# A recommender's output layer: half of its sum moved from TensorE to VectorE, and its matmul behind the second Gram

### Which function is being tuned?

```python
e = jnp.stack([tbl_0[ids[:, 0]], ..., tbl_25[ids[:, 25]]], axis=1)
combined = jnp.concatenate([dense_output[:, None, :], e], axis=1)      # 2048 x 27 x 128
interactions = jnp.einsum('bfd,bgd->bfg', combined, combined)
z = jnp.concatenate([dense_output, interactions[:, iu, ju]], axis=1)   # iu, ju: upper triangle
h = jnp.concatenate([z, dense_output], axis=1)
h = jnp.maximum(h @ W_top1 + b_top1, 0.0)    # 607 x 512
h = jnp.maximum(h @ W_top2 + b_top2, 0.0)    # 512 x 256
y = h @ W_top3                               # 256 x 1
```

### What was edited?

VectorE multiplies each half of `hidden2` (128 x 256) by its column of the output weights and adds the two, with `row_number`'s unused PSUM columns for the first product; TensorE sums the result over the partitions with one matmul against a column of ones. That matmul stands behind the second Gram; the second half of layer 2 stands behind the remaining transposes. ScalarE runs the two ReLUs apart and copies `y` behind the Gram's blocks; SyncE's store of the second but last result stands behind the last shift transfers.

```diff
+        ones = sbuf("ones", [128, 1], f32)
+        first_products = row_number[:, 256:256 + PAIR]
+        products = hidden2[:, 0, :]
 ...
 SyncE, last pair:
             for c in range(SHIFTS):
                 place, source = packed_rows(c, 0, 1)
                 sp.dma_start(place, source).then_inc(z_half_shifted[0], 16)
-            store_y((last - 1) * PAIR, last)
             sp.wait_ge(gram_copied[0], 2 * GBANKS * PAIRS)
             sp.wait_ge(gram_copied[1], 2 * GBANKS * PAIRS)
             for c in range(SHIFTS - POOL_SHIFTS):
                 place, source = packed_rows(c, 1, 2)
                 sp.dma_start(place, source).then_inc(z_half_shifted[1], 16)
+            store_y((last - 1) * PAIR, last)
             store_y(last * PAIR, PAIRS + 1)
 ...
 VectorE:
+            dve.memset(ones[:, :], 1.0).then_inc(cleared, 1)
 ...
+            def multiply_outputs(n, width=PAIR):
+                dve.wait_ge(h2_ready, M2 * n + 1)
+                dve.tensor_scalar(first_products[:, 0:width], hidden2[:, 0, 0:width], w3s[:, 0:1], None,
+                                  ALU.mult).then_inc(first_products_made, 1)
+                dve.wait_ge(h2_ready, M2 * (n + 1))
+                dve.wait_ge(first_products_made, n + 1)
+                dve.scalar_tensor_tensor(products[:, 0:width], hidden2[:, 1, 0:width], w3s[:, 1:2],
+                                         first_products[:, 0:width], ALU.mult, ALU.add).then_inc(products_made, 1)
             def step(s, first, last):
                 copy_blocks(s, 0, first)
                 if not last:
                     for k in range(ONEHOT_SLOTS):
                         make_onehot(s + 1, k, False)
+                if not first:
+                    multiply_outputs(s - 1)
                 copy_blocks(s, 1, first)
 ...
             over_pairs(dve, step)
+            for u in range(2):
+                multiply_outputs(PAIRS - 1 + u, TILE)
 ScalarE:
             def relu2(s, halves=range(M2), n=PAIR, bank=x_bank[::-1]):
                 for m in halves:
                     act.wait_ge(h2_summed, M2 * s + m + 1)
+                    if m == 0 and not (isinstance(s, int) and s == 0):
+                        act.wait_ge(y_summed, s)
 ...
                 copy_transposes(s, 1, range(2))
                 if not first:
-                    relu2(s - 1)
+                    relu2(s - 1, range(1))
                 copy_transposes(s, 1, range(2, NGRP))
                 if not first:
+                    relu2(s - 1, range(1, M2))
+                copy_blocks(s, 1, first)
+                if not first:
                     copy_y(s - 1)
-                copy_blocks(s, 1, first)
                 if not last:
                     fill_features(s + 1)
 TensorE:
             def layer3(n, width=PAIR, out=None):
                 if out is None:
                     out = x_bank[1][0:1, 0:width]
-                    pe.wait_ge(h2_ready, M2 * (n + 1))
-                for k in range(M2):
-                    pe.wait_ge(h2_ready, M2 * n + k + 1)
-                    last_mm = pe.matmul(out, w3s[:, k:k + 1], hidden2[:, k, 0:width],
-                                        start=k == 0, stop=k == M2 - 1)
-                last_mm.then_inc(y_summed, 1)
+                pe.wait_ge(products_made, n + 1)
+                pe.matmul(out, ones[:, :], products[:, 0:width], start=True, stop=True).then_inc(y_summed, 1)
 ...
                 transpose_rows(s, 1, range(2))
                 if not first:
                     layer2(s - 1, 0)
+                transpose_rows(s, 1, range(2, NGRP))
+                if not first:
                     layer2(s - 1, 1)
-                transpose_rows(s, 1, range(2, NGRP))
+                multiply_features(s, 1, first)
                 if not first:
                     layer3(s - 1)
-                multiply_features(s, 1, first)
                 if last:
                     return
```

More of the change, by code:

```diff
@@ L157, in build @@
         h2_ready = sem("h2_ready")
+        first_products_made = sem("first_products_made")
+        products_made = sem("products_made")
         y_summed = sem("y_summed")
@@ L578, in step @@
                     layer2(s - 1, 0)
-                    layer2(s - 1, 1)
                 transpose_rows(s, 1, range(2, NGRP))
                 if not first:
+                    layer2(s - 1, 1)
+                multiply_features(s, 1, first)
+                if not first:
                     layer3(s - 1)
-                multiply_features(s, 1, first)
                 if last:
@@ L593, in step @@
                     pe.wait_ge(tail_weights_loaded, 64)
-            pe.wait_ge(cleared, 2)
+            pe.wait_ge(cleared, 3)
             fill_features(0, True)
```

### What does the profiler show before the change?

How to read it: one execution, slowest core, us unless ns; L and a number is a source line. 1 busy time by engine, 2 the same in 40 slices (tenths; PEclk the granted TensorE clock), 3 DMA queues, 4 the chain that set the end, 5 groups by cost and what they waited for, 6 DMA issues and landing times.

```text
span 397.4 us, 9874 instructions
## 1 busy us (share of the span) xinstructions
PE 349.0 (88%) x4036; PEld 324.7 (82%) x4036; DVE 233.3 (59%) x213; ACT 168.7 (42%) x361; POOL 263.1 (66%) x278
## 2 busy tenths in 40 slices
PE   0267357669999999999999999999999999999996
PEld 0267357569988998899988998899989988999895
DVE  3577352678564774579275939394848665782020
ACT  1123144523445344454545444544463455345542
POOL 5787777376777777777777777777777777740010
PEclk9995758889999999999999999999999999999999
DMA  5447777224432325232522351235224332310010
GB/s 185 159 157 205 191 196 229 75 58 92 106 116 54 89 68 163 52 74 67 170 53 67 78 172 53 61 84 165 60 53 91 99 126 53 83 48 2 18 23 3
DMA packets 15395, 38.70 MB, mean 97 GB/s; under 512 B 5968, under 2 KB 7484, under 8 KB 14225
## 3 DMA queue, kind: packets, MB, share of 16 engines
q0 software_dynamic: 8768, 17.85, 18.2%
q1 hardware_dynamic: 6609, 20.60, 17.0%
HBM read 35.34 MB, written 0.01 MB: 89 GB/s over the span
## 4 chain that ended last, share of the span: by engine, by line
PE 77%; DMA 10%; SPq 9%; DVE 3%; issue 1%; ACT 1%; DVEq 0%
PE x_bank L466 34%; PE g_bank L505 15%; PE x_bank L537 9%; PE t_bank L480 7%; DMA blocks<-tbl 6%; PE x_bank L552 6%; PE x_bank L525 3%; DMA b2s<-b 3%; SPq L215 2%; SPq L218 2%; DVE onehot L306 2%; PE x_bank L562 2%; SPq L217 1%; SPq L263 1%; PE g_bank L537 1%; SPq L219 1%
## 5 line engine op out<-in xcount | busy, mean ns | idle before, releaser
L277 POOL DMA_INDIRECT rows<-tbl,index x272 | 261.6, 962 | 92.0 <-issue 80.8
L466 PE MATMUL x_bank<-onehot,table_hi 125*128 125x256 f32 x624 | 163.3, 299 | 35.2 <-DVE table_lo L298 34.0
L306 DVE TENSOR_TENSOR onehot<-ids,row_number 125x2048 fp32r<-125x2048 int32 (+1 forms) x72 | 173.0, 2459 | 14.4 <-PE x_bank L466 11.1
L466 PE MATMUL x_bank<-onehot,table_lo 125*128 125x256 f32 x624 | 159.2, 293 | 0.0
L466 PEld LDWEIGHTS x_bank<-onehot,table_hi 125*128 125x128 f32 x624 | 125.8, 202 | 37.4 <-issue 36.9
L466 PEld LDWEIGHTS x_bank<-onehot,table_lo 125*128 125x128 f32 x624 | 126.0, 202 | 0.0
L320 DVE COPY blocks<-g_bank 26x208 f32<-26x208 f32 x128 | 46.6, 364 | 99.9 <-PE g_bank L505 91.1
L404 ACT ACTIVATE features<-x_bank 128x256 f32<-128x256 f32 x72 | 45.5, 632 | 89.2 <-PE x_bank L466 86.3
L505 PEld LDWEIGHTS g_bank<-features 128*58 128x58 f32 x2048 | 59.7, 136 | 16.7 <-issue 8.5
L505 PE MATMUL g_bank<-features 128*58 128x52 f32 x2048 | 63.2, 220 | 9.0 <-DVE blocks L320 3.4
L371 ACT ACTIVATE blocks<-g_bank 26x208 f32<-26x208 f32 x128 | 43.2, 338 | 31.3 <-PE g_bank L505 25.6
(11 more groups left out here) (28 smaller groups left out, 79.4 us busy)
## 6 DMA issues: line engine op xcount, KB each, us to landing
ids<-ids_onehot SPq DMA_DIRECT2D x8, 1152.0 KB
rows<-tbl,index POOLq DMA_INDIRECT x272
blocks<-tbl SPq DMA_DIRECT2D x6, 500.0 KB
blocks<-tbl SPq DMA_DIRECT2D x3, 625.0 KB
dense<-dense_t SPq DMA_DIRECT2D x1, 1024.0 KB, 31.9
w1z<-w_pairs SPq DMA_DIRECT2D x1, 756.0 KB
z<-blocks SPq DMA_DIRECT2D x7, 78.0 KB
hidden<-w_dense SPq DMA_DIRECT2D x1, 512.0 KB, 26.4
```

The lines of the kernel that those rows point to most:

```text
L277: pool.indirect_dma_start(out=rows[u][:, n, :], out_offset=None, in_=tables[GATHER_FIELDS[n]], in_offset=bass.IndirectOffsetOnAxis(ap=inde ...
L306: dve.tensor_tensor(onehot[k % ONEHOT_SLOTS][0:KROWS, :, :], ids[0:KROWS, PAIR * k:PAIR * (k + 1)].unsqueeze(1).broadcast_to([KROWS, KTS[k ...
L466: last_mm = pe.matmul(x_bank[k % 2][:, 0:PAIR], table[0:KROWS, kt, :], onehot[k % ONEHOT_SLOTS][0:KROWS, kt, :], start=kt + part == 0, sto ...
```

### How fast was the old version?

| | |
|---|---|
| time, median of 3 (lowest to highest) | 397.53 us (397.32 to 399.44) |
| the profiled execution's own time | 399.17 us |
| its span | 397.4 us |
| TensorE busy (matmuls) | 349.0 us, 88% |
| VectorE / ScalarE / GpSimd busy | 233.3 us, 59% / 168.7 us, 42% / 263.1 us, 66% |
| from 180 to 220 us: TensorE / VectorE / ScalarE / GpSimd busy | 39.90 / 25.56 / 18.94 / 30.25 us of 40 |
| granted TensorE clock from 140 to 380 us | 1.00 |
| output layer on TensorE (L562), in 32 + 4 recorded matmuls | 7.9 + 0.6 us |

### Faster or slower?

The kernel now needs 1.0% less time.

| | before | changed |
|---|---|---|
| time, median of 6 (lowest to highest) | 397.73 us (397.22 to 399.44) | 394.29 us (392.18 to 395.45) |
| ratio, 95% interval | 1 | 0.990 [0.9867, 0.9933] |
| span of the profiled execution | 397.4 us | 392.2 us |
| its first ReLU of layer 2 at | 122.46 us | 121.46 us |
| from there to the same ReLU of the last step, six steps on | 250.99 us | 247.68 us |

What follows compares the result with a forecast made beforehand. TensorE, busy 39.90 of 40 us in the loop, was taken as the bound. Gains of 3.1 us in six steps and 0.95 in the last, minus 0.4 at the end, sum to 3.65 us: 393.9 us predicted, range 392.6 to 395.9.

Steps and rivals of the forecast that it cites:

- The loop: Six loop steps: Gram about 1.1 us earlier, output matmul 0.45 behind it, up to 0.1 waiting for VectorE; 3.1 us gained.
- The start of the Gram: Second Gram of a loop step: starts about 1.1 us earlier, as ScalarE's transpose copies end before it.
- the matmul behind it: Output matmul behind the second Gram in a loop step: two passes remain, costing TensorE 0.45 us.
- VectorE's term: Loop step: VectorE's second operation, estimated at 0.42 us, may hold the third Gram bank up to 0.1 us.
- The last step: Last step: output matmul lies off the path, which goes through the copies and shift transfers; about 0.95 us gained.
- The very end: Kernel's end: VectorE's sum, about 0.3 us plus a handover, between last ReLU and last matmul; 0.4 us lost.
- The sum: Whole kernel: the gains of loop and last step less the loss at the end, 3.65 us.
- The way to the other side: Two Gram banks of each step wait 0.7 us for copies, the end costs 1 us: 399 us; chance of slower 0.04.

### Why was the prediction right?

393.9 us was predicted, in a range from 392.6 to 395.9, and 394.29 us was measured, 3.4 us less than before by the medians, a ratio of 0.990.

**The main cause.** The second Gram (TensorE's products of a tile's features with themselves) starts 1.08 us earlier in each of the six loop steps, and 0.95 us earlier in the last step, because the new order (the second half of layer 2 behind the remaining transposes, the output matmul behind the Gram) lets that half of layer 2 run while ScalarE copies the transposes. Before, the Gram began 0.23 us after those copies ended, at 3.68 us behind the first ReLU of layer 2; now it begins at 2.60 us, straight behind layer 2, with the copies 0.87 us past. The output matmul, now behind the Gram, takes 0.52 us of that back, where four passes take 0.96. With the order alone (the second half of layer 2 behind the transposes, the old four passes behind the Gram) a step took 41.71 us against 41.82 before and 41.27 changed; with the halving alone (one matmul and VectorE's two operations, in the old place ahead of the Gram) it took 41.84 us. So neither part is worth much in the loop without the other: the order makes 0.11 us a step, the halving nothing, both 0.55.

**The loop: 0.6 us a step less 0.1 for VectorE, 3.1 us in all** was the forecast (six times 0.5 is 3.0; the terms as they stand, 1.1 - 0.45 - 0.1 = 0.55 a step, give 3.3). Measured 3.31 us, 0.55 a step. The start of the Gram (1.1 us forecast, 1.08 measured) was read rightly from the rows of before, the matmul behind it nearly so (0.45 and 0.52). The 0.1 us by which VectorE's second operation was to hold the third Gram bank did not come: its sum ended 1.10 us behind the Gram's start and not 1.2, and the Gram lasted 3.86 us where it had lasted 3.85. Two sizes in that estimate were off and nearly cancelled: the operation took 0.48 us where 0.42 was assumed, but the ReLU ahead of it started 0.11 us behind the Gram's start, where 0.2 was assumed, and the handover to VectorE took 0.04 us, where the forecast left about 0.1. So the step is right in its mechanism, and partly by luck in its size: VectorE's term too large by 0.1, the matmul too small by 0.07.

**The last step: 0.95 us, because the output matmul lies off the path there.** Measured: the Gram started 2.61 us behind the first ReLU of layer 2 instead of 3.56, and the shift transfers (the DMAs that bring the copied blocks into the input of layer 1) followed it at 4.66 us in both kernels. TensorE's wait for them fell from 1.76 to 0.45 us, which is where the output matmul and the copy of y went. The store of the earlier result, now behind the transfers, has a part in this: with the store put back ahead of them the trace shows them 0.74 us later and the end 0.80 us longer, though the timed runs of that kernel (median 393.94 us) don't show it.

**The very end: 0.4 us lost to VectorE's hop.** The hop itself cost 0.39 us (1.22 us from the last ReLU to the copy of y, 0.83 before). What the forecast left out is that the single matmul for the tile before it also stands on the path: layer 2 of the last tile started 0.22 us sooner after the shifted data came (3.68 instead of 3.90 us). So the end lost about 0.2 us, not 0.4. With 0.08 us less in the shift transfers themselves, which no forecast had, 0.95 - 0.39 + 0.22 + 0.08 is the measured 0.86 us.

**The sum.** 3.65 us was forecast; 3.31 + 0.86 = 4.17 us is what the traces show behind the first ReLU, and the medians differ by 3.44 us. That the medians' difference comes within about 0.2 us of the forecast is luck: the interval of the ratio (0.9867 to 0.9933) is 2.6 us wide. The start, the same program in all kernels but for a small memset, moves by up to 3.8 us from trace to trace (the first ReLU of layer 2 at 119.65 to 123.41 us; what moves it was not looked into), so differences of some tenths of a microsecond are read from the steps and not from the times.

**The way to the other side** was that VectorE's sum delays the block copies, and with them the Gram, which was to make 399 us. It was close by the trace: 0.01 us lay between the sum's end and the first copy. That the sum is on the path as soon as something waits for it was shown by putting the output matmul ahead of the Gram: TensorE then idled 1.08 us in each step and the kernel was 1.0% slower than before.

### What carries over to other kernels?

Work taken off the busiest engine gains only if that engine has other work ready in its place: ahead of an operation that another engine's copies release, two passes less just became a wait. Look for what releases the next large operation, put independent work into that gap, and set the short, late result behind the large operation, where its chain through two other engines is hidden. At the very end, where nothing hides it, trading passes for two VectorE operations has its price: 0.39 us here, of which a shorter matmul elsewhere on the path gave 0.22 back.

### What was not expected of the hardware?

VectorE's two operations took longer than estimated: 0.487 and 0.480 us at 256 columns (0.42 had been taken from a copy of 208 columns that lasts 0.364) and 0.354 and 0.347 us at 128. The 128 columns more cost 0.133 us, 1.04 ns each, which leaves about 0.22 us beside the columns; in the 512-column add of this kernel (0.692 us) the same 1.04 ns a column leaves 0.16 us.

The Trainium skill's page "VectorE: DVE Perf Modes", section "The TRN2 errata — SBUF-src ops pay a fixed extra latency per instruction", gives (N+151)/0.96 ns for a float32 add of two tensors; by it an operation of 256 columns would take 0.424 us (an estimate from the page), and 512 columns 0.691. The 512-column add agrees with 0.692 us; the two operations with a column of weights as a scalar operand and a product in PSUM are 0.06 us longer than the page's 0.424, and the measurement decides.
